# A graph-attention and mixture-of-experts kernel: its node stage reordered, with earlier loads and split stores

**Profile.** One profiled execution on the slowest core, in us unless ns is written; L12 is line 12 of the kernel. 1 busy time (PEld: TensorE's weight loads), 2 busy tenths in 40 slices (PEclk: granted clock), 3 DMA queues, 4 the chain that ended last, 5 costly groups with the idle time before them and its releaser, 6 DMA issues.

```text
span 2428.7 us, 35725 instructions
## 1 busy us (share of the span) xinstructions
PE 2033.7 (84%) x9433; PEld 1633.4 (67%) x9433; DVE 1750.9 (72%) x3142; ACT 1112.9 (46%) x2116; POOL 1152.9 (47%) x1126
## 2 busy tenths in 40 slices
PE   4886888888888888888888659999999749999994
PEld 2554667777777777677767536666666638888884
DVE  5774999999999999999999725555555534444442
ACT  0002677777767777777777412222222113333331
POOL 1113776666666666666766001222222324444442
PEclk7998899999999999999999869999999969999997
DMA  6665888888888888888888252222222134444445
GB/s 193 215 204 204 280 283 263 251 264 259 257 267 252 267 263 256 263 252 258 263 259 268 69 180 66 79 79 79 80 79 66 42 99 72 70 71 79 71 71 141
DMA packets 243603, 427.18 MB, mean 176 GB/s; under 512 B 45167, under 2 KB 151560, under 8 KB 243129
## 3 DMA queue, kind: packets, MB, share of 16 engines
q0 software_dynamic: 86496, 241.66, 34.9%
q1 hardware_dynamic: 148696, 169.81, 22.2%
q10 hardware_dynamic: 8321, 14.63, 1.8%
HBM read 346.04 MB, written 86.34 MB: 178 GB/s over the span
## 4 chain that ended last, share of the span: by engine, by line
PE 46%; DVE 30%; issue 16%; POOL 2%; ACT 2%; DMA 1%; ACTq 1%; DVEq 0%; SPq 0%; POOLq 0%
PE ps L1199 8%; PE ps L1209 8%; PE ps L1066 8%; PE ps L1171 7%; DVE arena L1461 7%; PE ps L1146 7%; DVE S L1465 7%; DVE arena L1500 5%; DVE arena L1452 5%; PE ps L1156 2%; ACT hots L927 2%; DVE Mm L1493 2%; PE ps L965 1%; PE ps L1164 1%; PE ps L1189 1%
## 5 line engine op out<-in xcount | busy, mean ns | idle before, releaser
L734 POOL DMA_INDIRECT arena<-kv_rows,epk x816 | 786.1, 963 | 360.0 <-issue 241.9
L1099 PE MATMUL ps<-arena,hots 128*128 128x264 f32 x1632 | 422.8, 417 | 111.1 <-issue 105.6
L1099 PEld LDWEIGHTS ps<-arena,hots 128*128 128x128 f32 x1632 | 327.8, 206 | 182.9 <-issue 124.2
L1066 PE MATMUL ps<-q_win,hots 128*128 128x256 f32 x1632 | 393.7, 396 | 0.0
L1066 PEld LDWEIGHTS ps<-q_win,hots 128*128 128x128 f32 x1632 | 314.4, 198 | 49.1 <-issue 3.5
L770 POOL DMA_INDIRECT sum_rows<-arena,to_node x112 | 193.9, 1731 | 254.0 <-DVE arena L1758 202.7
L694 POOL TENSOR_TENSOR rs<-ve,half 128x3 f32<-128x3 f32 (+2 forms) x60 | 54.1, 901 | 546.3 <-DVE ve L1573 379.5
L868 ACT ACTIVATE far_e<-iota,negrel 128x128 bf16<-128x128 f32 x816 | 248.8, 390 | 0.0
L1452 DVE TENSOR_TENSOR arena<-arena,ps 128x2048 f32<-128x2048 f32 x102 | 232.1, 2275 | 22.4 <-DMA arena<-kv_rows,epk 19.9
L1461 DVE TENSOR_TENSOR arena<-arena,ps 128x1024 f32<-128x1024 f32 x204 | 240.2, 1215 | 6.1 <-PE ps L1066 6.1
L1465 DVE TENSOR_REDUCE S<-arena 128x64 f32<-128x2048 f32 x102 | 233.0, 2284 | 1.8
(11 more groups left out here) (212 smaller groups left out, 2732.5 us busy)
## 6 DMA issues: line engine op xcount, KB each, us to landing
efb<-in_edge_attr SPq DMA_DIRECT2D x102, 256.0 KB, 4.5
dst_row<-dst SPq DMA_DIRECT2D x102, 256.0 KB, 4.6
arena<-xs_rows SPq DMA_DIRECT2D x56, 260.0 KB, 3.3
acc_rows<-osb SPq DMA_DIRECT2D x102, 132.0 KB
arena<-kv_rows,epk POOLq DMA_INDIRECT x816, 4.4
q_win<-q_rows SPq DMA_DIRECT2D x102, 128.0 KB
kv_rows<-early SPq DMA_DIRECT2D x49, 256.0 KB, 2.3
arena<-in_L_ffn_W ACTq DMA_DIRECT2D x16, 512.0 KB, 10.3
```

What stands on the lines that cost most here:

```text
L734: pool.indirect_dma_start(kv[2 * r + u][:, j, :], None, kv_rows[:, :], bass.IndirectOffsetOnAxis(ap=epk[:, r, u, j, 0:1].bitcast(i32), axi ...
L1066: last = nc.tensor.matmul(bank(Q_BANK + 2 * n, 2)[:, j * D:(j + 1) * D], hot_n[u][:, n * (CH // 2) + j, :], q_win[:, u, :], start=True, st ...
L1099: last = nc.tensor.matmul(bank(SEG_BANK)[:, 0:ACC], hot_e[u][:, j, :], kv[2 * r + u][:, j, 0:ACC], start=j == 0, stop=j == CH - 1)
```

**Old kernel.**

| | before |
|---|---|
| median of three runs | 2431.56 us (2429.93 to 2432.61) |
| profiled execution | 2430.44 us, span 2428.7 us |
| busy over the span | TensorE 84%, VectorE 72%, ScalarE 46%, GpSimd 47% |
| 1560 to 1700 us (node stage), busy of 140 us | TensorE 127.56, VectorE 81.72, ScalarE 31.75, GpSimd 40.81; granted clock 0.99 |
| 1391 to 1432 us (edge stage to node stage) | TensorE 8.67 of 41 us, granted clock 0.60 |
| 1952 to 1980 us (node stage to expert stage) | TensorE 1.08 of 28 us |

**Computes.**

```python
h0 = layernorm(x)
xn = layernorm(h0) * ln1_g + ln1_b
attn = edge_attention(xn, edge_index, edge_attr_64, edge_weight)   # softmax over the edges of a node
x1 = h0 + alpha * (attn @ Wo + bo)
ff = gelu((layernorm(x1) * ln2_g + ln2_b) @ W1 + b1) @ W2 + b2
x2 = x + x1 + beta * ff            # x is the input
x3 = layernorm(layernorm(x2)) * gamma + beta_m
top2, w = top_k(x3 @ Wr + br, 2), softmax of the two
out = x2 + sum over the two experts e of w_e * (gelu(x3 @ M1[e] + mb1[e]) @ M2[e] + mb2[e])
```

**Modification.** Four parts. The program of TensorE is rewritten so that other matmuls stand between a transpose and the matmuls that read its copy; ScalarE and VectorE follow that order, and the last two groups have two tiles each where they had three and one. The first two groups' loads are issued in the last slot of the edge stage, into tiles that this stage no longer uses. The 16 loads of weights move from ScalarE's queue to SyncE's, one behind each group. The blank block is made early in another tile, and its nine stores are split over SyncE (four), ScalarE (three) and GpSimd (two, behind the last scatter); the turns of the expert stage are worked out in four wide operations instead of 21 narrow ones.

```diff
+        got = [t[:, :, :].rearrange("p u n -> p (u n)")[:, 0:NT * ACC].rearrange("p (t n) -> p t n", t=NT) for t in (efb, efT)]
+        passed = far_n[:, :].bitcast(f32)[:, 0:MTILES * (NE - 1)].rearrange("p (i e) -> p i e", e=NE - 1)
+        blank = dst_row[:, :, :].rearrange("p u e -> p (u e)").bitcast(f32)[:, 0:2 * XW]
+        assert 2 * XW <= EC
...
-            return min(NT, TILES - g * NT)
+            return NT if g < NG - 2 else (TILES - (NG - 2) * NT) // 2
...
+            def node_in(g):
+                n, j, r0 = tiles_in(g), g % 2, tile_at(g) * P
+                if g >= 2:
+                    sp.wait_ge(x1_ready, g - 1)
+                sp.dma_start(got[j][:, 0:n, :], acc_rows[r0:r0 + n * P, :].rearrange("(t p) d -> p t d", p=P)).then_inc(got_in[j], 16)
+                sp.dma_start(h0_nd[j][:, 0:n, :], h0_rows[r0:r0 + n * P, :].rearrange("(t p) d -> p t d", p=P)).then_inc(h0_ld[j], 16)
+                full = n if g < NG - 1 else n - 1
+                sp.dma_start(x_nd[j][:, 0:full, :], x[r0:r0 + full * P, :].rearrange("(t p) d -> p t d", p=P)).then_inc(xr_ld[j], 16)
+                if full < n:
+                    sp.dma_start(x_nd[j][0:LAST, full, :], x[r0 + full * P:N, :]).then_inc(xr_ld[j], 16)
+
...
                 def slot(k, r, i):
+                    if not runs(k):
+                        sp.wait_ge(acc_out, 16 * (NCH - 3))
+                        sp.wait_ge(efT_ps, NCH)
+                        sp.wait_ge(ep_ps, NCH)
+                        node_in(0)
+                        node_in(1)
...
                 sp.dma_start(sum_rows[r0:r0 + n * P, :].rearrange("(t p) d -> p t d", p=P), x2_nd[g % 2][:, 0:n, :]).then_inc(x2_stored[g % 2], 16)
 
-            node_in(0)
-            node_in(1)
+            def weights_in(n):
+                e = n // 2
+                if n % 2 == 0:
+                    sp.dma_start(m1_sb[:, e, :, :], M1[e, :, :].rearrange("(k p) n -> p k n", p=P)).then_inc(w_ld, 16)
+                else:
+                    sp.dma_start(m2_sb[:, e, :, :], M2[e, :, :].rearrange("(c p) n -> p c n", p=P)).then_inc(w_ld, 16)
+
             for g in range(NG):
                 if g + 2 < NG:
                     node_in(g + 2)
                 node_out(g)
+                if g < 2 * NE:
+                    weights_in(g)
+            assert NG >= 2 * NE
 
             def sorted_rows(i):
...
                 sp.wait_ge(x2_stored[j], 16 * len(range(j, NG, 2)))
-            sp.wait_ge(pads_known, 1)
-            for e in range(NE):
-                r0 = sp.value_load(pad_i[0:1, e:e + 1], min_val=0, max_val=NE * CAP - MT)
-                sp.dma_start(xs_rows[bass.ds(r0, MT), :].rearrange("(p t) d -> p (t d)", p=P), blank).then_inc(pads_out, 16)
-            sp.dma_start(xs_rows[NE * CAP:NE * CAP + MT, :].rearrange("(p t) d -> p (t d)", p=P), blank).then_inc(pads_out, 16)
             sp.wait_ge(turns_known, 1)
-            sp.wait_ge(pads_out, 16 * (NE + 1))
+            sp.wait_ge(pads_out, 16 * 7)
+            sp.wait_ge(last_pads, 16 * 2)
             for i in range(MTILES):
                 sorted_in(i)
...
                     power += 1
+
+            pool.wait_ge(pads_known, 1)
+            for e in range(6, NE):
+                r0 = pool.value_load(pad_i[0:1, e:e + 1], min_val=0, max_val=NE * CAP - MT)
+                pool.dma_start(xs_rows[bass.ds(r0, MT), :].rearrange("(p t) d -> p (t d)", p=P), blank).then_inc(last_pads, 16)
 
             for i in range(MTILES):
...
 
-            for e in range(NE):
-                act.dma_start(m1_sb[:, e, :, :], M1[e, :, :].rearrange("(k p) n -> p k n", p=P)).then_inc(w_ld, 16)
-            for e in range(NE):
-                act.dma_start(m2_sb[:, e, :, :], M2[e, :, :].rearrange("(c p) n -> p c n", p=P)).then_inc(w_ld, 16)
-
-
             def across(dest, n, ps_sem, done_sem, count):
                 act.wait_ge(ps_sem, count)
                 nc.scalar.copy(dest[:, :, 0:n * P].rearrange("p k (t n) -> p t k n", n=P),
                                bank(0, 2)[:, 0:n * 2 * P].rearrange("p (t k n) -> p t k n", k=2, n=P)).then_inc(done_sem, 1)
 
+            def hidden(g, chunks):
+                n = tiles_in(g)
+                for c in chunks:
+                    act.wait_ge(h_ps, g * GC + c + 1)
+                    nc.scalar.activation(hid_nd[:, c, 0:n * P], bank(4 + c % 2)[:, 0:n * P], ACT.Gelu, bias=bias_T[:, c:c + 1]).then_inc(h_ready, 1)
+
             for g in range(-1, NG + 1):
                 if node_turn(g):
-                    n = tiles_in(g)
-                    across(x1_T, n, t1_ps, t1_done, g + 1)
-                    for c in range(GC):
-                        act.wait_ge(h_ps, g * GC + c + 1)
-                        nc.scalar.activation(hid_nd[:, c, 0:n * P], bank(4 + c % 2)[:, 0:n * P], ACT.Gelu, bias=bias_T[:, c:c + 1]).then_inc(h_ready, 1)
+                    hidden(g, range(GC - 2))
                 if node_turn(g + 1):
                     across(attn_T, tiles_in(g + 1), t0_ps, t0_done, g + 2)
+                if node_turn(g):
+                    hidden(g, range(GC - 2, GC))
                 if node_turn(g - 1):
                     across(x3_T, tiles_in(g - 1), t2_ps, t2_done, g)
-
+                if node_turn(g + 1):
+                    across(x1_T, tiles_in(g + 1), t1_ps, t1_done, g + 2)
+
+            act.wait_ge(pads_known, 1)
+            for e in range(3, 6):
+                r0 = act.value_load(pad_i[0:1, e:e + 1], min_val=0, max_val=NE * CAP - MT)
+                act.dma_start(xs_rows[bass.ds(r0, MT), :].rearrange("(p t) d -> p (t d)", p=P), blank).then_inc(pads_out, 16)
             act.wait_ge(turns_known, 1)
             act.dma_start(mb2_b, mb2.rearrange("e d -> (e d)").partition_broadcast(P)).then_inc(mb2_ld, 16)
...
-                    last.then_inc(f_ps, 1)
-                if node_turn(g - 1):
-                    n = tiles_in(g - 1)
-                    pe.wait_ge(both_ready, g)
-                    ranks = bank(3)[:, 2 * P:2 * P + n * NE]
-                    nc.tensor.matmul(ranks, tri[:, :], both[:, 0:n, :].rearrange("p t e -> p (t e)"), start=True, stop=False)
-                    nc.tensor.matmul(ranks, ones[:, :], seen[:, 0:n, :].rearrange("p t e -> p (t e)"), start=False, stop=True).then_inc(rank_ps, 1)
+            def attended_across(g):
+                node_across(attn, tiles_in(g), attn_ready, t0_ps, g + 1)
+
+            def projection(g):
+                n = tiles_in(g)
+                pe.wait_ge(t0_done, g + 1)
+                if g >= 3:
+                    pe.wait_ge(slots_ready, g - 2)
+                for t in range(n):
+                    for k in range(2):
+                        last = nc.tensor.matmul(bank(2, 2)[:, t * D:(t + 1) * D], attn_T[:, k, t * P:(t + 1) * P], wo[:, k, :], start=k == 0, stop=k == 1)
+                last.then_inc(o_ps, 1)
+
+            def first_across(g):
+                if g >= 2:
+                    pe.wait_ge(logits_read, g - 1)
+                node_across(x1_nd, tiles_in(g), x1_ready, t1_ps, g + 1)
+
+            def hidden(g, chunks):
+                n = tiles_in(g)
+                pe.wait_ge(t1_done, g + 1)
+                for c in chunks:
+                    if g * GC + c >= 2:
+                        pe.wait_ge(h_ready, g * GC + c - 1)
+                    for k in range(2):
+                        last = nc.tensor.matmul(bank(4 + c % 2)[:, 0:n * P], w1[:, k, c * P:(c + 1) * P], x1_T[:, k, 0:n * P], start=k == 0, stop=k == 1)
+                    last.then_inc(h_ps, 1)
+
+            def second_across(g):
+                if g + 2 < NG:
+                    pe.wait_ge(t0_done, g + 3)
+                node_across(x3_nd[g % 2], tiles_in(g), x3_ready, t2_ps, g + 1)
+
+            def router(g):
+                n = tiles_in(g)
+                pe.wait_ge(t2_done, g + 1)
+                for t in range(n):
+                    for k in range(2):
+                        last = nc.tensor.matmul(bank(1)[:, 2 * P + t * NE:2 * P + (t + 1) * NE], x3_T[:, k, t * P:(t + 1) * P], wr[:, k, :], start=k == 0, stop=k == 1)
+                last.then_inc(r_ps, 1)
+
+            def outputs(g, t, chunks):
+                for c in chunks:
+                    last = nc.tensor.matmul(bank(6, 2)[:, t * D:(t + 1) * D], hid_nd[:, c, t * P:(t + 1) * P], w2[:, c, :], start=c == 0, stop=c == GC - 1)
+                return last
+
+            def ranks(g):
+                n = tiles_in(g)
+                pe.wait_ge(both_ready, g + 1)
+                at = bank(3)[:, 2 * P:2 * P + n * NE]
+                nc.tensor.matmul(at, tri[:, :], both[:, 0:n, :].rearrange("p t e -> p (t e)"), start=True, stop=False)
+                nc.tensor.matmul(at, ones[:, :], seen[:, 0:n, :].rearrange("p t e -> p (t e)"), start=False, stop=True).then_inc(rank_ps, 1)
+
+            attended_across(0)
+            projection(0)
+            first_across(0)
+            for g in range(NG):
+                n = tiles_in(g)
+                hidden(g, range(2))
```

(97 more changed lines are left out.)

**Outcome.** The edit saved 3.9% of the run time.

The changed kernel takes 2335.65 us (median of four runs, 2335.23 to 2336.11) against 2431.26 us before: a ratio of 0.9607, 95% interval 0.959 to 0.9623. The ratios of the last two experiments leave out one slow run of the kernel before, of 6440.16 us.

A forecast was written before the change was run, and what follows sets the result against it. TensorE was taken to limit the node stage, busy 127.56 of 140 us. Savings of 38 + 23 + 4 + 10 = 75 us from 2431.6 gave about 2357, taken as 2358 us for small new waits; range 2340 to 2384.

The forecast's parts named there:

- the covered waits: Node stage: nearly all TensorE waits behind transposes, 39.9 us together while ScalarE copies, would go; 38 us saved.
- The start: Node stage start: with early loads and weights on another queue, ScalarE's first copy comes about 2 us after the last edge sums; 23 us saved.
- The last two groups: End of the node stage: splitting the last tiles evenly shortens the serial end; an estimate of 4 us.
- The joint to the expert stage: Second joint, where TensorE idles 26.62 us: blank stores issued from three queues beside the scatters; 10 us saved.
- scatter, landing and load, some 17 us: Second joint: what would remain of TensorE's 26.62 us idle once the blank stores are issued beside the scatters.
- less if they slow the scatters: Second joint: proviso that the 10 us saving shrinks if the blank stores slow the scatters; no size given.
- The way to the other side: Node stage: normalisation before W1, about 7 us, uncovered in all 17 groups; 119 us more, about 2476 us; chance of slower 0.02.

The follow-up runs named there:

- the last two experiments: Against the changed kernel: GpSimd's two blank stores moved to SyncE, 2333.73 us; and the last two groups put back to three and one tile, 2340.81 us.

**Why the prediction was right on the direction and the place, and short by 22 us.**

The main cause of the measured gain of 95.6 us is the new order of TensorE's matmuls in the node stage, which covers three copies in each group. With that order alone put back, and all else of the change kept, the kernel took 2390.67 us, 55.0 more, and its steady group 30.44 us as before, where the changed one takes 27.03.

**The term that was mis-sized most: the covered waits, forecast 38 us, measured 55.4 over fifteen groups.** The prediction took the idle ahead of the W1, Wo and router matmuls (39.9 us between 1430 and 1900 us) for the whole price of the stops, that is, of the copies that TensorE waits for. That step failed, in two ways. First, a stop costs more than its idle time: with one copy of the three uncovered the group grew by 1.15 us (28.18 against 27.03), 0.81 of it the copy, 0.06 the handing over, and 0.27 that the profile draws as busy: the eight matmuls behind the copy took 2.85 us and fed ones 2.58. Of the 0.27, some 0.1 is the first weight load, which in a stream begins ahead of its matmul, and 0.16 the end of the last transpose, under which a stream already begins the next matmul. Three stops make 3.41 us per group, 51.2 us in fifteen. Second, in two of the groups of before the 48 W2 matmuls took 12.14 us and not 10.46, at a granted clock of 0.87: 3.4 us that the changed kernel does not pay. The last 0.9 us lies in the first and last periods, which hold less work than the steady ones. With the old order put back alone, three such groups came back (12.1 us each), and the fifteen together took 458.75 us, where they took 458.76 before. None of the six traces with one stop per group or none has such a group. So it goes with the stops; why the clock fell in those groups and not in the others, the runs leave open.

The page "TensorE: Matmul & The Clock Gate" of the Trainium skill, section "Step-by-step: what each phase is for", has the emptying of the array behind one matmul overlap the filling for the next, which an isolated matmul cannot have. The trace agrees in that the stream begins a matmul 0.16 us before the drawn end of the transpose ahead of it. The page "Perfetto Trace Analysis" of the Trainium skill, section "Identifying the Most-Contended Engine", warns that the busy share of matmuls is no good measure of how close TensorE is to its limit, and names the arithmetic done as a share of the peak, and the weight loads' busy share, instead. The trace agrees: between 1500 and 1800 us of the kernel before, matmuls were busy for 273 of 300 us, which leaves 9%, but the period fell by 11%, and weight loads, busy for 209 of the 300 us before, were busy for 235 after.

**The start, forecast 23 us, measured 27.5.** Early loads and weights off ScalarE's queue were rightly named, and neither does it alone. With the weights back on ScalarE's queue the kernel took 2355.13 us (19.5 more): ScalarE was held for 18.58 us before its first copy. With the first groups' loads late again it took 2346.56 (10.9 more). The two overlap, as their sum of 30.4 exceeds 27.5. The term was short because the copy came 0.65 us behind the start of the last edge copy, where it was 25.55 before: 24.9 us, and not 23. The prediction also left the clock out: without the long pause the Wo matmuls ran at 2.4 GHz, 2.86 us, and not at 1.2 GHz, 5.49. That is 2.6 us more, and the two make the 27.5.

**The last two groups, forecast 4 us, measured 9.1.** The prediction gave its 4 us as an estimate, without a working, and for the even split alone. With groups of three and one put back the kernel took 2340.81 us, 5.2 more, and that stretch 6.0 more. With the old order of the matmuls put back, and the even split kept, the stretch was 3.9 longer. So the split was worth more than forecast, and the order, which the forecast of this term left out, gives the rest; the two overlap, as 9.9 exceeds 9.1.

**The joint to the expert stage, forecast 10 us, measured 4.6.** The stores did start early (2.0 us behind the count of the experts' rows, where it was 11), as forecast, but the step "scatter, landing and load, some 17 us" failed: the joint took 22.6 us. The last store was issued 12.9 us nearer to that count than before and landed only 4.6 us nearer, 12.05 us after its issue, where it had been 3.74. With GpSimd's two stores moved to SyncE the kernel took 2333.73 us, within the spread, and the joint stayed at 22.55: GpSimd's queue is ruled out. The volume alone does not explain it, as the same stores and the broadcast landed in 12.6 us before and in 17.0 now. What is new is that they run beside the last scatters, the last of which landed 11.1 us after its issue, where it had been 7.5. The prediction had named that ("less if they slow the scatters") without a price; that it is the cause is argued, not tried.

This term erred the other way: three terms were 27 us too small in all and this one 5.4 too large, so the total came out nearer than its parts.

**The way to the other side did not come.** The prediction's strongest way to a slower kernel was that the normalisation that leads to W1 would stand uncovered, about 7 us in each group. In the changed kernel TensorE was busy for 300.00 of 300 us in the steady stage: the slack of VectorE that the prediction read from the trace was enough.

**What to carry to other kernels.**

A stop of TensorE between a transpose and the matmuls that read its copy costs more than the idle in front of them: compare how long the same matmuls take behind a stop and in a stream, and add the difference (here 0.89 us of idle made 1.15). When matmuls are the limit of a stage, put other ready matmuls behind every transpose, and judge by the period of the chain. Transfers that are issued in a row on an engine that also computes hold that engine for as long as they take to issue; spread them over a stage that has room, on the queue of an engine that does not compute. And a transfer that is issued earlier does not land earlier by as much: judge it by its landing (here 12.9 us of issue gave 4.6 of landing).

**What the runs showed of the hardware.**

With stops of 0.89 us, three in each group, in two of fifteen groups before, and in three with the old order put back, the W2 matmuls took 12.1 us and not 10.46, at a granted clock of 0.86 to 0.87, in the middle of an otherwise full stage. The changed kernel, without such stops, ran at 1.00 between 1500 and 1800 us, and so did the one with a single stop per group. A stop of 0.89 us of idle lengthened the chain by 1.15 us.

With the weights back on its queue, issuing 16 loads of 512 KB held ScalarE for 18.58 us, even without the first groups' loads beside them: the first eight took 4.44 us, the second eight 14.28. Nine stores of 260 KB, a broadcast of 1,024 KB and scatters in one stretch: the last store landed 12.05 us after its issue from GpSimd's queue and 10.05 from SyncE's, where the median was 4.0 us for the nine of before, issued in a row by SyncE behind the scatters.
